# Heads: shared-bank uses on other half steps, the key load ahead of the scatter; first feed-forward: scatter order and an earlier preparation

**Trace summary.** The page is one execution under the profiler, slowest core; times in us unless marked ns, Lnnn a source line. Parts: engine busy times, 40 slices in busy tenths (PEclk is TensorE's granted clock), DMA queues, the critical chain, the costliest instruction groups (busy, mean ns, idle before and its releaser), DMA issues.

```text
span 1037.9 us, 16641 instructions
## 1 busy us (share of the span) xinstructions
PE 891.3 (86%) x4850; PEld 583.0 (56%) x4850; DVE 704.7 (68%) x1808; ACT 586.0 (56%) x1264; POOL 475.0 (46%) x615
## 2 busy tenths in 40 slices
PE   4777776799996999999999999989999998999950
PEld 2345443588885555555555555545455546888840
DVE  3888888356463877787877878767877845555642
ACT  4776654263443376666666666656675675544420
POOL 1557767463361244435547355153261402315565
PEclk9877876699999699999999999999999999999985
DMA  8996001133344435062351623405225102334442
GB/s 302 403 328 234 18 16 36 57 115 103 106 117 148 157 96 179 38 212 72 104 172 54 215 68 105 161 33 167 98 95 179 63 1 62 88 96 136 119 137 68
DMA packets 92838, 128.62 MB, mean 124 GB/s; under 512 B 10768, under 2 KB 63376, under 8 KB 88336
## 3 DMA queue, kind: packets, MB, share of 16 engines
q1 hardware_dynamic: 74480, 68.22, 19.8%
q0 software_dynamic: 17408, 58.74, 17.9%
q10 hardware_dynamic: 864, 0.60, 0.2%
HBM read 71.94 MB, written 59.77 MB: 127 GB/s over the span
## 4 chain that ended last, share of the span: by engine, by line
PE 63%; DVE 20%; issue 5%; POOL 4%; ACT 3%; DMA 3%; SPq 1%; POOLq 0%; DVEq 0%; ACTq 0%
PE banks L1580 10%; PE banks L1612 10%; PE banks L1600 8%; PE banks L1534 7%; PE banks L1322 4%; PE banks L1508 3%; PE banks L1520 3%; PE banks L1509 3%; PE banks L1510 3%; DVE mpad_even L720 3%; DVE mpad_odd L720 3%; PE banks L1328 2%; DMA res<-in_x 2%; POOL ybuf L1159 2%; DVE tsum L569 2%
## 5 line engine op out<-in xcount | busy, mean ns | idle before, releaser
L996 ACT ACTIVATE wstage<-banks 128x512 f32<-128x512 f32 x512 | 273.4, 598 | 141.3 <-PE banks L1600 139.2
L1580 PE MATMUL banks<-room 128*128 128x512 f32 x512 | 230.1, 458 | 23.1 <-issue 8.1
L720 DVE TENSOR_REDUCE mpad_even<-banks 128x1 fp32r<-128x512 f32 x256 | 163.3, 682 | 67.1 <-PE banks L1580 66.4
L1600 PE MATMUL banks<-qpm,room 128*128 128x512 f32 x512 | 202.6, 400 | 1.3 <-ACT wstage L996 1.3
L720 DVE TENSOR_REDUCE mpad_odd<-banks 128x1 fp32r<-128x512 f32 x256 | 162.7, 682 | 21.2 <-PE banks L1580 20.5
L1159 POOL DMA_INDIRECT ybuf<-ys,yslots x128 | 122.3, 956 | 99.9 <-DMA ys<-yrow 49.7
L1580 PEld LDWEIGHTS banks<-room 128*128 128x128 f32 x512 | 99.5, 195 | 112.7 <-DVE mpad_odd L720 45.5
L1612 PE MATMUL banks<-wstage 128*32 128x512 f32 x1024 | 136.8, 606 | 1.9 <-ACT wstage L996 1.9
L1142 POOL DMA_INDIRECT xs<-xn_ff,slots x96 | 94.2, 981 | 68.0 <-DVE slots L469 40.7
L688 DVE TENSOR_TENSOR prod<-banks,gel 128x512 f32<-128x512 f32 x84 | 57.8, 689 | 95.3 <-ACT gel L969 95.2
L1600 PEld LDWEIGHTS banks<-qpm,room 128*128 128x128 f32 x512 | 97.1, 191 | 21.3 <-ACT wstage L996 8.6
(11 more groups left out here) (175 smaller groups left out, 1398.6 us busy)
## 6 DMA issues: line engine op xcount, KB each, us to landing
room<-kd POOLq DMA_DIRECT2D x32, 1024.0 KB, 6.7
xs<-yrow SPq DMA_DIRECT2D x9, 2048.0 KB, 14.6
xin<-xs SPq DMA_DIRECT2D x168, 64.0 KB
ys<-yrow SPq DMA_DIRECT2D x42, 256.0 KB, 2.3
room<-qd POOLq DMA_DIRECT2D x32, 256.0 KB, 4.8
qd<-qh SPq DMA_DIRECT2D x64, 64.0 KB
kd<-kh SPq DMA_DIRECT2D x64, 64.0 KB
res<-in_x SPq DMA_DIRECT2D x8, 256.0 KB, 5.9
```

The lines of the kernel that those rows point to most:

```text
L720: dve.tensor_reduce(mpad[group % 2][:, at % T, hh, ONE:ONE + 1], scored[:, :], AX.X, ALU.max, negate=True).then_inc(m["sc_max"], 1)
L996: act_e.activation(eb[:, n % EBUFS, h * S:(h + 1) * S], bank[KEY_BANKS[key % 3]][:, :], ACT.Exp, scale=SCALE_B).then_inc(m["st_exp"], 1)
L1580: pe.matmul(bank[SCORE_BANKS[n % 3]][:, :], qp[:, g, t * P:(t + 1) * P], kp[:, hh, g, :], start=True, stop=True).then_inc(m["sc_ps"], 1)
L1600: pe.matmul(bank[KEY_BANKS[n % 3]][:, :], kp[:, hh, g, t * P:(t + 1) * P], qpm[:, g % 2, :], start=True, stop=True).then_inc(m["st_ps"], 1)
```

**Starting point.**

- median of 3 runs: 1038.1 us (1035.92 to 1044.36)
- profiled execution, its time / span: 1039.73 us / 1037.9 us
- TensorE, matmul busy: 891.3 us, 86% of the span
- VectorE / ScalarE / GpSimd busy: 704.7 / 586.0 / 475.0 us
- share of the chain that ended last: TensorE 63%, VectorE 20%, issue 5%, GpSimd 4%, ScalarE 3%, DMA 3%
- mean granted TensorE clock: 0.925

**Task.**

```python
x = x + chunked_attention(layernorm(x))
x = x + ffn(layernorm(x))          # the first feed-forward
x = x + head_attention(layernorm(x))
x = x + ffn(layernorm(x))          # the second, same weights

def head_attention(x):             # 16 heads of width 8, 512 tokens a batch
    q, k, v = split(x @ qkv_w.T + qkv_b)
    attention = softmax(q @ k.T / sqrt(8))
    return (attention @ v) @ fc_w.T + fc_b

def ffn(x):                        # top 2 of 8 experts
    logits = rms_scaled(x) @ router_w
    return sum over the two best experts e of
        weight_e * ((gelu(x @ gate0_e) * (x @ gate1_e)) @ linear_e)
```

**Modification.** Heads: `prepare_at` and `finish_at` put their pieces on other half steps, on all engines alike, so that two uses of bank 7 stand on different half steps more often; the rows of a finished group are transposed half a step sooner, a batch's keys are rounded one step sooner, the output of the heads is added two steps later, and the combine of the first feed-forward's results is spread otherwise. On GpSimd `split`, and the first query and key load of the next batch, stand ahead of the scatter. First feed-forward: one more scatter ahead of the last batch's deviation, the preparation of the first heads batch some four steps sooner, `heads_out(0, g)` inside the loop, two quads sooner, and `gathered(0, 3)` ahead of the first heads batch. Second feed-forward: the first columns are transposed ahead of the heads' last sums, an activation with the gelu function on one column stands ahead of it on ScalarE, and its combines are put on pairs of steps.

```diff
@@ -56,7 +56,8 @@
 N_EARLY, N_CONST = 6, 11
-COMBINED = ((7, 0), (7, 1), (8, 0), (8, 1))
+COMBINE_STEPS = (28, 32, 35, 39, 43)
+COMBINED = ((8, 0), (8, 1), (9, 1), (10, 0))
 STEPS = G * T
@@ -87,7 +88,7 @@
         cols = sb("cols", [P, 8 + GH])
-        bqs = sb("bqs", [P, 1])
+        bqs, warm = sb("bqs", [P, 1]), sb("warm", [P, 1])
         rows = sb("rows", [P, 5, P])
@@ -364,9 +365,9 @@
                         rows_out(q - 2)
-                if f == 0:
-                    for g in range(G):
-                        heads_out(0, g)
+                    if f == 0 and q == q1 - 3:
+                        for g in range(G):
+                            heads_out(0, g)
                 rows_out(q1 - 2)
@@ -744,14 +745,14 @@
                     normalise(b, G - 1)
-                if at == (4, 0):
+                if at == (6, 0):
                     heads_out(b)
-                if at == (4, 1):
+                if at == (6, 1):
                     dve.wait_ge(m["res_b"], b + 1)
...
                     row_statistics(b, b + B, "ff")
-                if at == (5, 0):
+                if at == (7, 0):
                     moments(b + B, "ff")
@@ -773,15 +774,15 @@
             def prepare_at(b, at):
-                if at == (0, 1):
+                if at == (0, 0):
                     if not at_first(b):
...
                     row_statistics(b, b + B, "in")
-                if at == (1, 0):
+                if at == (0, 1):
                     moments(b + B, "in")
-                if at == (5, 1):
+                if at == (7, 1):
                     values_in(b)
@@ -801,32 +802,31 @@
                 chunks_beside(s)
-                if s == 28:
+                if s == 26:
                     combine(0, 0)
-                if 32 <= s < 36:
-                    combine(0, 1, s - 32)
-                if 37 <= s < 41:
-                    combine(0, 2, s - 37)
-                if s == 29:
+                if 29 <= s < 33:
+                    combine(0, 1, s - 29)
+                if 34 <= s < 38:
+                    combine(0, 2, s - 34)
+                if s == 27:
+                    prepare_at(0, (0, 0))
                     prepare_at(0, (0, 1))
-                    prepare_at(0, (1, 0))
-                if s == 37:
-                    prepare_at(0, (5, 1))
+                if s == 33:
+                    prepare_at(0, (7, 1))
             def heads_beside(s):
                 if s in (1, 4):
-                    finish_at(B - 1, {1: (1, 0), 4: (4, 0)}[s])
+                    finish_at(B - 1, {1: (1, 0), 4: (6, 0)}[s])
                 if s in (4, 8, 9, 11):
-                    for at in {4: ((4, 1), (5, 0)), 8: ((11, 0), (11, 1)), 9: ((12, 0), (12, 1)), 11: ((13, 1), (14, 0), (14, 1), (15, 0))}[s]:
+                    for at in {4: ((6, 1), (7, 0)), 8: ((11, 0), (11, 1)), 9: ((12, 0), (12, 1)), 11: ((13, 1), (14, 0), (14, 1), (15, 0))}[s]:
                         finish_at(B - 1, at)
...
                     finish_at(B - 1, (15, 1))
-                if 28 <= s < 44:
-                    combine(1, (s - 28) // 4, s % 4)
-                if s in (44, 45):
-                    combine(1, 4, 2 * (s - 44))
-                    combine(1, 4, 2 * (s - 44) + 1)
+                for b, first in enumerate(COMBINE_STEPS):
+                    if s in (first, first + 1):
+                        combine(1, b, 2 * (s - first))
+                        combine(1, b, 2 * (s - first) + 1)
             feed_forward(0, ahead_beside)
@@ -972,9 +972,13 @@
                 copy(acts[:, p % 2, :], bank[4][:, :]).then_inc(m["acts_ready"], 1)
+            def ff_begin(f):
+                act_e.activation(warm[:, :], consts[:, 0, 0:1], ACT.Gelu_apprx_tanh)
+                ff_high(FF_QUADS[f][0])
             def feed_forward(f, beside):
                 q0, q1, n = ff_steps(f)
-                ff_high(q0)
                 for s in range(n + 2):
@@ -1007,7 +1011,7 @@
                     sums_out(b, G - 1)
-                if at == (3, 0):
+                if at == (1, 1):
                     act_e.wait_ge(m["ont_ps"], b + 1)
@@ -1015,22 +1019,25 @@
                     routed_exponentials(b + B)
+            def query_high(b):
+                act_e.wait_ge(m["qv_ready"], b * 2 + 1)
+                if b:
+                    for g in range(G):
+                        act_e.wait_ge(m[f"placed_{g}"], 16 * COPIES * b)
+                copy(qh[:, :], qv[:, :]).then_inc(m["qh_ready"], 1)
             def prepare_at(b, at):
-                if at == (2, 1):
+                if at == (2, 0):
                     act_e.wait_ge(m["bxt_ps"], b + 1)
                     copy(xt["in"][:, :], bank[7][:, :]).then_inc(m["bxt_ready"], 1)
-                if at in ((3, 1), (4, 1)):
-                    n = at[0] - 3
+                if at in ((3, 0), (3, 1)):
+                    n = at[1]
+                    if n == 1:
+                        query_high(b)
                     act_e.wait_ge(m["bqkv_ps"], b * 3 + n + 1)
...
                 if at == (4, 0):
-                    act_e.wait_ge(m["qv_ready"], b * 2 + 1)
-                    if b:
-                        for g in range(G):
-                            act_e.wait_ge(m[f"placed_{g}"], 16 * COPIES * b)
-                    copy(qh[:, :], qv[:, :]).then_inc(m["qh_ready"], 1)
-                if at == (5, 0):
                     act_e.wait_ge(m["qv_ready"], b * 2 + 2)
@@ -1054,22 +1061,22 @@
                 chunks_beside(s)
-                if s == 33:
-                    prepare_at(0, (2, 1))
-                if s in (35, 36):
-                    for at in {35: ((3, 1), (4, 0)), 36: ((4, 1), (5, 0))}[s]:
+                for n, at in {29: (2, 0), 31: (3, 0), 32: (3, 1), 33: (4, 0)}.items():
+                    if s == n:
                         prepare_at(0, at)
...
                 if s in (2, 7, 9):
-                    finish_at(B - 1, {2: (3, 0), 7: (10, 0), 9: (12, 0)}[s])
+                    finish_at(B - 1, {2: (1, 1), 7: (10, 0), 9: (12, 0)}[s])
+            ff_begin(0)
             feed_forward(0, ahead_beside)
...
             heads_batch(B - 1, True, False)
+            ff_begin(1)
             finish_at(B - 1, (0, 0))
@@ -1202,11 +1209,12 @@
             scatter(4)
+            scatter(5)
             deviation(B - 1, "ff")
...
             route_scale(B - 1)
-            for b in range(5, B):
-                scatter(b)
+            scatter(6)
+            scatter(7)
             gathered(0, 0)
@@ -1270,21 +1278,18 @@
                     heads_bias(i + 1)
-                if i == 0:
-                    gathered(0, 3)
+                    split(i + 1)
+                    queries_in(i + 1, 0)
+                    keys_in(i + 1, 0)
                 if i >= 2:
                     scatter(B + i - 2)
-                if prepare:
-                    split(i + 1)
                 if finish:
...
                 if prepare:
-                    values_placed(i + 1, 0)
-                    queries_in(i + 1, 0)
-                    keys_in(i + 1, 0)
                     queries_in(i + 1, 1)
...
                     keys_in(i + 1, 1)
+                    values_placed(i + 1, 0)
                     values_placed(i + 1, 1)
@@ -1302,6 +1307,7 @@
                 values_placed(0, g)
+            gathered(0, 3)
             heads_batch(0, False, True)
@@ -1548,12 +1554,12 @@
                     pe.wait_ge(m["place_read"], B - 1)
+                    ff_columns(q0)
                 else:
...
                 experts = {p0: ff_experts(p0, words)}
-                ff_columns(q0)
                 for s in range(n + 2):
@@ -1629,14 +1635,14 @@
             def finish_at(b, at):
-                if at == (1, 0):
+                if at == (0, 1):
                     to_rows(b, G - 1)
-                if at == (3, 0):
+                if at == (1, 1):
                     side_free()
...
                     side_used("ont_ready", b + 1)
-                if at == (4, 0):
+                if at == (5, 1):
                     side_free()
@@ -1650,7 +1656,7 @@
                     side_used("lg_ready", b + B + 1)
-                if at == (13, 0):
+                if at == (13, 1):
                     side_free()
@@ -1691,7 +1697,7 @@
                         values(i, s - 1)
-                    if at in ((5, 0), (9, 0), (13, 0)):
+                    if at in ((4, 1), (8, 1), (12, 1)):
                         to_rows(i, s // T - 1)
@@ -1704,15 +1710,16 @@
                 chunks_beside(s)
-                if s == 33:
+                if s == 29:
                     side_used("count_read", 2)
-                if s in (33, 35, 36, 37):
-                    prepare_at(0, {33: (2, 1), 35: (3, 1), 36: (4, 1), 37: (5, 1)}[s])
+                for n, at in {29: (2, 0), 31: (3, 0), 32: (3, 1), 33: (7, 0)}.items():
+                    if s == n:
+                        prepare_at(0, at)
             def heads_beside(s):
                 if s in (0, 2, 3, 7, 8, 11, 13):
```

(4 more changed lines are left out.)

**After the run.** Change in run time: +0.6%.

| | before | after |
|---|---|---|
| median (20 runs each) | 1037.96 us | 1044.69 us |
| ratio, 95% interval | | 1.006 (1.0043 to 1.0077) |
| profiled span | 1037.9 us | 1044.3 us |
| start to the first expert matmul | 194.0 | 191.5 |
| from there to the first score | 141.7 | 155.3 |

The kernel became 0.6% slower. The lower four lines are the first and last start times of three lines of the kernel, and differences of these. The stretch up to the first score lost 13.6 us, the heads lost 0.8 us where a gain was forecast, the second feed-forward won 5.5 us.

The account below looks back on a forecast made before the run. TensorE's waits at the hand-over (7.8 us) and in the heads (17.6 us) were taken to lie on the path. Net gains of 5, 5 and 2 us took 1038.1 to 1026 us, expected between 1013 and 1040.

Parts of the forecast that it names:

- The new wait: Heads: TensorE waits for the routed normalisation behind eight scatters, 2.5 to 3.3 us in five batches, giving back about 12.6 us.
- The key load ahead of the scatter: Heads, GpSimd: issuing the load before the scatters should remove TensorE's 8.1 us of waits for the next batch's keys.
- The gain in the heads: Heads: 17.6 us of TensorE waits for the next batch's keys and the shared bank should go; net gain 5 us.
- The hand-over: First feed-forward into heads: the 7.8 us wait for first keys goes, 3 us charged for late normalisation; net gain 5 us.
- The second feed-forward: Second feed-forward: earlier columns and gelu activation bring about 2 us.
- The way to a slower kernel: Heads and first feed-forward: scatter's place costs 35 us, a stall 8 us, ending at 1054 us; chance of slower 0.11.

**Why the prediction was wrong.**

It forecast 1026 us, a gain of about 12; the kernel took 1044.69 us, 6.7 us more than before. The main cause is the scatter's new place on GpSimd, behind the next batch's query and key load and ahead of the routed normalisation (the layer norm of the rows for the second feed-forward, which TensorE transposes next): with the scatter alone put back the kernel took 1016.49 us, 28.2 less, and with split and load alone moved ahead of the scatter in the kernel before, 1075.03 us, 37 more. The second cause is the hand-over from the first feed-forward to the heads, which lost 10.6 us instead of winning 5.

**The new wait: foreseen, and mis-sized.** The prediction saw that the eight scatters would delay the normalisation in the five batches that both scatter and prepare a next batch. It put the wait at 2.5 to 3.3 us each and took about 12.6 us off a gain of 17.6. The wait measured 4.3 us each, 21.4 in all. Its timing was nearly right: in the batch looked at, the normalised rows came 17.1 us after the load issue (575.63 to 592.75) where 16.5 were reckoned, and TensorE was ready 13.1 us after it (592.90 less the idle 4.22, less 575.63) where 13.2 were; that gives 3.3 us as reckoned and some 4 as measured, and the sum took the low end, 2.5. What it left out is what follows the wait: the matmuls behind it run slower. Behind one of the five the granted clock was 0.50 for 5 us, and over the heads TensorE worked 8.7 us longer for the same instructions than with the scatter put back. 17.4 us of idling and 8.7 of slower work make the 26 us between the two kernels' heads, 508 and 482 us. The price was 26 us in the heads, 28 in the whole kernel, not 12.6.

**The key load ahead of the scatter: a gain that wasn't there.** The prediction counted on this move for the 8.1 us that TensorE waited for the next batch's keys. But the load never waited for the scatter: it waits for SyncE's writes of the keys, and went out 7.7 to 7.8 us behind the split of the keys in the kernel before, in the changed one and in the one with the scatter put back alike. With the move alone, 7.3 of the 8.1 us stayed; with the change but the scatter put back, the waits for keys did not come back (0.7 us at most). What took them away is thus another part of the change; the keys rounded a step sooner are the likely one, which was not tried alone.

**The gain in the heads: real, and larger than reckoned.** The waits for the bank and the keys went. Without the scatter's move the heads took 482 us against 507 before, 25 less where 17.6 were forecast. Idle time fell by 19 us and work by 6; how that divides among the moved pieces was not tried one by one. With the scatter moved the gain and the loss cancel: from the first score to the last transposed score the heads lost 0.8 us where 5 were to be won. That the whole kernel came out only 0.6% slower is this cancelling, and not a sign of a small error.

**The hand-over: the step that failed in sign.** The prediction had the first keys ready when the feed-forward ends and charged only 3 us for the first heads batch's normalisation, which comes behind GpSimd's gathers: a net gain of 5. That wait measured 4.1 us, and the 7.8 us for the keys did go. But it took the stores of the output rows, which now stand behind the 24 writes of queries and keys in SyncE's list, for free: the store was issued 15.7 us after the first of them and landed 14.9 us after that, and TensorE waited 14.5 us for the buffer. With the whole part in the first feed-forward undone the kernel took 1034.09 us, 10.6 less. That order alone was not the price: with the writes alone put back it took 1043.95, since 8.8 us for the first keys came back and a second heads normalisation, behind the gather of the fourth batch in GpSimd's list, came 5.2 us late. GpSimd's and SyncE's lists make one chain here, and freeing one link only let the next one be waited for. Which of the moved pieces costs how much of the 10.6 us stays open.

**The second feed-forward: right in sign, too small.** Its stretch from the last transposed score to the end fell from 178.2 to 172.7 us, 5.5 where 2 were forecast without a reason given. The kernels tried with this part of the change took 172.5 to 174.6 us for it, the other one without it 180.8; which piece brings it was not tried.

**The way to a slower kernel** that the prediction named, at 1054 us, had the two places right: 35 us for the scatter and a stall of 8 us at the hand-over, offset by the 7.8 us for the first keys. Measured were 28.2 us, and stalls of 14.5 and 4.1 us that left a net loss of 10.6. The larger gains elsewhere kept the total at 1044.69, still above 1040, the upper end of what was expected.

Left open: a kernel with the scatter put back and the first feed-forward's part undone was not run; that it would lie near 1006 us (1044.69 - 28.2 - 10.6) is argued only, and the writes and the scatter, both put back in one kernel, did not add (1020.33 us, against 1016.49 with the scatter alone).

**What to carry to other kernels.**

On an engine that works off one list in order, work that fills a wait is free only where that wait is: the same eight scatters left no wait of TensorE ahead of a wait of 7 us, and cost 28 us of the kernel behind it. Before an issue is moved forward, look at what it waits for itself: the key load stood idle for the landing of its own inputs (0.74 us in the kernel before, 6.45 us with the scatters out of its way), so the move could not bring it sooner. Then list what stands behind it and when each of those is needed, stores into double buffers included, and count the queue's landing time too. And price an idle gap of TensorE as the gap and the slower matmuls after it.

**What the runs showed of the hardware.**

The same row store that lands in 2.3 us in the median landed 14.86 us after its issue when 24 writes of 64 KB stood just ahead of it on the same engine's list and the key loads ran beside them; with 6 writes ahead the copy that needs its buffer waited 0.2 us. With the writes put back behind the loop, the last of the 24 itself landed 14.93 us after its issue. The Trainium skill (DMA: Bandwidth & Descriptors, Queues, rings and completion order) states that a DMA engine takes the descriptors of one issuing engine's ring in order, though a later one may finish its write first; the late landing agrees with that, but no run here tells the writes ahead from the loads beside.

TensorE's matmul busy time was no guide: 891.3 us before and 889.9 after, while the kernel became slower. The Trainium skill (Trainium Kernel Development and Optimization, Performance Expectations) calls it a bad metric for how close a kernel is to its limit; these two numbers agree.
